# Gate and up products of one hidden tile issued in turns, contraction slice by slice

**Trace summary.** The page is one execution under the profiler, slowest core; times in us unless marked ns, Lnnn a source line. Parts: engine busy times, 40 slices in busy tenths (PEclk is TensorE's granted clock), DMA queues, the critical chain, the costliest instruction groups (busy, mean ns, idle before and its releaser), DMA issues.

```text
span 706.5 us, 8892 instructions
## 1 busy us (share of the span) xinstructions
PE 683.0 (97%) x3237; PEld 559.9 (79%) x3244; DVE 378.6 (54%) x492; ACT 202.2 (29%) x311; POOL 23.1 (3%) x35
## 2 busy tenths in 40 slices
PE   5899999999999999999999999999999999999993
PEld 3688888788887888878888788878888788887793
DVE  3487643845258261763527553483616726185448
ACT  4364322224221241213322142212422124121230
POOL 1110001000010000100001000100001000010010
PEclk9799999999999999999999999999999999999998
DMA  7375100032001220030100310002100200003001
GB/s 248 135 282 175 63 7 0 1 120 67 2 0 45 74 67 0 0 119 3 63 0 0 119 62 5 0 21 98 66 1 0 85 34 2 1 0 120 2 1 60
DMA packets 21419, 37.91 MB, mean 54 GB/s; under 512 B 6642, under 2 KB 7682, under 8 KB 21138
## 3 DMA queue, kind: packets, MB, share of 16 engines
q1 hardware_dynamic: 20834, 36.64, 15.1%
q10 hardware_dynamic: 464, 0.85, 0.4%
q0 software_dynamic: 96, 0.05, 0.1%
HBM read 29.15 MB, written 8.39 MB: 53 GB/s over the span
## 4 chain that ended last, share of the span: by engine, by line
PE 93%; DVE 3%; issue 3%; POOL 1%; ACT 0%; DVEq 0%; POOLq 0%
PE bank L384 46%; PE acc L384 22%; PE bank L423 5%; PE bank L422 5%; PE bank L421 5%; PE bank L348 4%; PE bank L453 3%; DVE per_token L773 1%; DVE per_token L781 1%; DVE h L789 0%; PE bank L594 0%; DVE h L791 0%; DVE xc L926 0%; DVE q L794 0%; PE bank L591 0%
## 5 line engine op out<-in xcount | busy, mean ns | idle before, releaser
L384 PE MATMUL bank<-y_hi,ffn 128*128 128x512 f32 x704 | 277.1, 394 | 8.1 <-POOL flags L953 7.5
L384 PE MATMUL bank<-y_lo,ffn 128*128 128x512 f32 x704 | 275.4, 391 | 0.0
L384 PEld LDWEIGHTS bank<-y_hi,ffn 128*128 128x128 f32 x704 | 133.1, 189 | 37.4 <-issue 9.1
L384 PEld LDWEIGHTS bank<-y_lo,ffn 128*128 128x128 f32 x704 | 133.0, 189 | 27.7
L384 PE MATMUL acc<-hid_hi,ffn 128*128 128x512 f32 x348 | 136.0, 391 | 0.0
L384 PE MATMUL acc<-hid_lo,ffn 128*128 128x512 f32 x348 | 135.4, 389 | 0.0
L732 DVE SCALAR_TENSOR_TENSOR hid<-bank,vecs,gated 128x512 f32<-128x512 f32 x88 | 65.3, 742 | 104.3 <-PE bank L384 104.1
L645 ACT ACTIVATE hid_hi<-hid 128x512 fp32r<-128x512 f32 x88 | 55.6, 632 | 187.1 <-DVE hid L732 184.1
L636 ACT ACTIVATE gated<-bank,vecs 128x512 f32<-128x512 f32 x88 | 60.6, 688 | 140.6 <-PE bank L384 140.5
L738 DVE TENSOR_TENSOR hid_lo<-hid,hid_hi 128x512 fp32r<-128x512 f32 x88 | 60.9, 692 | 65.7 <-ACT hid_hi L645 65.7
L773 DVE TENSOR_REDUCE per_token<-h 128x512 f32<-128x2048 f32 (+2 forms) x10 | 31.0, 3097 | 88.4 <-ACT h L649 88.4
(11 more groups left out here) (121 smaller groups left out, 558.0 us busy)
## 6 DMA issues: line engine op xcount, KB each, us to landing
xr<-x_rows SPq DMA_DIRECT2D x8, 1024.0 KB, 5.2
xc<-x_cols SPq DMA_DIRECT2D x32, 256.0 KB, 3.6
out<-xc SPq DMA_DIRECT2D x28, 256.0 KB, 2.0
xc<-ffn_w SPq DMA_DIRECT2D x4, 768.0 KB, 4.4
w_stage<-ffn_w SPq DMA_DIRECT2D x3, 768.0 KB, 5.8
h<-ffn_w SPq DMA_DIRECT2D x3, 768.0 KB, 4.9
per_token<-qw_t SPq DMA_DIRECT2D x1, 1024.0 KB, 7.4
w_stage<-w_t SPq DMA_DIRECT2D x1, 1024.0 KB, 7.6
```

Of the source, the lines that this page charges most:

```text
L384: mm = pe.matmul(psum, lhs[k][exact], part if exact else part.bitcast(F32), start=first and k == 0 and part is hi[k], stop=last and k == n ...
```

**Starting point.**

| | before |
|---|---|
| time, median of 3 runs (lowest to highest) | 707.93 us (707.29 to 707.94) |
| the profiled execution: its time, its span | 708.69 us, 706.5 us |
| TensorE matmul busy | 683.0 us (97% of the span) |
| TensorE weight load busy (overlaps matmul) | 559.9 us (79%) |
| VectorE busy | 378.6 us (54%) |
| ScalarE busy | 202.2 us (29%) |
| granted TensorE clock, mean | 0.989 |
| gate and up matmuls, as the page lists them | 704 with the high part of y (mean 394 ns), 704 with the low part (mean 391 ns) |

**Task.**

```python
y = einsum('bct,bcd->bdt', x, mix_weights[idx])      # mix, 64 x 64 per batch
g = einsum('th,ih->ti', y, gate_w) * gate_s          # 512 -> 1408
u = einsum('th,ih->ti', y, up_w) * up_s              # 512 -> 1408
x1 = x + einsum('ti,hi->th', silu(g) * u, down_w) * down_s
h = x1 @ W.T + adapter(x1) * scaling                 # low-rank adapter per batch
out = x1 + (quantise(h) @ ternary(weight).T + bias)
```

**Modification.**

`gate` and `up` become one function. For each slice and each part of y it issues the gate matmul and then the up matmul. A tile's matmuls are the same in number, shape and operands; the two banks now alternate. The waits are the same too, but both stand ahead of the tile's first matmul, where the wait for up's bank stood ahead of the first up matmul.

```diff
-            def gate(i, exact, ready=None):
-
-                a, b = 2 * (i % 2), 2 * (i % 2) + 1
-                split_products(bank[a][:], [weight(i, 0, k) for k in range(KD)], ys_hi, ys_lo, exact,
-                               True, True, ready).then_inc(gate_done, 1)
-                return a, b
-
-            def up(i, b, exact):
-                split_products(bank[b][:], [weight(i, 1, k) for k in range(KD)], ys_hi, ys_lo, exact,
-                               True, True).then_inc(up_done, 1)
+            def gate_up(i, exact, ready=None):
+
+                gate, up = bank[2 * (i % 2)], bank[2 * (i % 2) + 1]
+                for k in range(KD):
+                    if ready is not None:
+                        pe.wait_ge(ready, k + 1)
+                    for part in (ys_hi[k], ys_lo[k]):
+                        for which, psum, done in ((0, gate, gate_done), (1, up, up_done)):
+                            mm = pe.matmul(psum[:], weight(i, which, k)[exact], part if exact else part.bitcast(F32),
+                                           start=k == 0 and part is ys_hi[k],
+                                           stop=k == KD - 1 and part is ys_lo[k])
+                            if k == KD - 1 and part is ys_lo[k]:
+                                mm.then_inc(done, 1)
...
                     elif i > 1:
                         pe.wait_ge(silu_done, n + i - 1)
-                    a, b = gate(i, exact)
-
                     if i == H_AT:
                         pe.wait_ge(h_out, (c - 1) * KD + 4)
...
                     elif i > 1:
                         pe.wait_ge(hid_done, n + i - 1)
-                    up(i, b, exact)
+                    gate_up(i, exact)
...
-                        a, b = gate(i, exact, y_lo_done if i == 0 else None)
-                        up(i, b, exact)
+                        gate_up(i, exact, y_lo_done if i == 0 else None)
```

More of the change, by code:

```diff
@@ L375, in mix, with split_products @@
                     mm.then_inc(mix_done, 1)
-            def split_products(psum, lhs, hi, lo, exact, first, last, ready=None):
+            def split_products(psum, lhs, hi, lo, exact, first, last):
                 n = len(lhs)
                 for k in range(n):
-                    if ready is not None:
-                        pe.wait_ge(ready, k + 1)
                     for part in (hi[k], lo[k]):
```

**Estimate beforehand.** TensorE, busy for 97% of the span, was taken to bound the kernel. 707.9 + 7.0 (tile 3, seven chunks) + 0.2 (tile 7) = 715.1 us, range 712.8 to 717.2 us.

**Outcome.** Slower: a run takes 1.1% more time than it did.

The changed kernel takes 714.89 us (median of 4 runs, 714.49 to 717.21) beside 707.76 us for the kernel before (707.29 to 707.94): 7.1 us more, ratio 1.0109 with a 95% interval of 1.0086 to 1.0131. The ratio agrees with the means of the runs, 715.37 and 707.69 us; one run of 717.21 us brings these to 7.7 us apart. The span of the profiled execution went from 706.5 to 712.7 us, the mean granted clock from 0.989 to 0.988.

The account below looks back on a forecast made before the run.

Parts of the forecast that it names:

- What a chunk loses: Tile 3's first matmul waits for ScalarE's last h copy: at least 0.80 us, about 1.0 us, 7.0 us in seven chunks.
- the restart: At tile 3, the signal and first weight load, no longer hidden, bring the loss from 0.80 to about 1.0 us.
- Nothing takes it up: After tile 3 in the seven chunks, TensorE has no idle time to absorb the 7.0 us.
- Tile 7: VectorE's second read ends at 308.30, gate starts at 308.31 anyway: 0 to 0.1 us a chunk, 0 to 0.7 in all.
- The order itself: Gate and up matmuls in turns: same count, same pace, so nothing expected from the new order.
- one of its two grounds: Quantised product, sharing no weights, also takes 0.227 us a matmul; the other ground: every matmul loads its weights anyway.
- The way to the other side: Shared moving operand or alternating banks give 0.213 us a matmul, 19 us back, near 696 us; faster by over 0.2%: 0.04.
- The later silu: Silu begins about 1.6 us later in a tile, but its product is needed only two tiles on.

**Why the prediction was right.**

**Cause.** The slowdown comes from one wait that moved ahead of work that used to hide it. The last h tile is written to the PSUM bank that up of tile 3 uses next, and ScalarE must first copy it out. Before, 8 gate matmuls (1.8 us), which go to another bank, ran in the meantime. With gate and up in turns, the second matmul of the tile needs that bank, and the wait stands ahead of the first. Moving this wait alone in the kernel before, with the order of the matmuls untouched, made 715.50 us beside 708.11 us (ratio 1.0108); the whole change made 714.89 us beside 707.76 us (1.0109). Putting gate ahead of the wait in tile 3 alone, with the new order in the other 81 of 88 tiles, gave 707.91 us, ratio 0.9998 (0.9989 to 1.0008).

**What a chunk loses.** Forecast was 1.0 us per chunk, from a copy that ended 0.80 us after the tile's old start plus some for the signal and the first weight load, in seven chunks 7.0 us. Measured, the stretch from the last h matmul to tile 3's first down matmul grew from 3.85 to 4.91 us, by 1.06 us. The copy ended 0.80 us after the tile would have started (284.53 against 283.50 + 0.23), as forecast. The rest is the restart, 0.26 us in place of the 0.2 us forecast: the first matmul came 0.14 us after the copy's end, since the weight load that had run beside the matmul before now starts 0.11 us after that end, with no earlier matmul beside it; and the 16 matmuls, start to start, took 3.74 us in place of 3.62. The Trainium skill ("TensorE: Matmul & The Clock Gate", in "Step-by-step: what each phase is for") says that TensorE pulls weight loads ahead of matmuls in flight. The trace agrees for the load without a wait (it and the last h matmul both started at 283.04); the one behind the wait stayed behind it, until 284.64.

**Nothing takes it up.** The forecast that a gap on TensorE is a loss of the whole kernel held: a chunk went from 83.24 to 84.33 us, and 7 x 1.09 = 7.6 us. The span of the profiled execution grew by less, 6.2 us, and two stretches outside the change make nearly all of the difference. The first 48 gate and up matmuls of the launch took 12.8 us, against 13.7 us before, as the engine came back to the full clock sooner after its idle time (granted clock 0.50 until 23 us in one, until 25 us in the other). With the wait alone moved, in the old order, these 48 took 13.2 us; in the two kernels with the new order outside part of tile 3, 13.4 and 13.5 us. So neither order owns the shorter start. And at the turn to the third chunk, at 170 us, the chain of before has 0.55 us of "issue", that of the changed kernel 0.02 us. Start to start, the two matmuls around it lie 0.93 us apart before and 0.41 us in the changed kernel; 0.85 us with the wait alone moved, 0.96 and 0.52 us in the two kernels with the new order outside part of tile 3. This too follows neither order, and its cause stays open. The runs' medians, 7.1 us apart, are what the forecast is held against.

**Tile 7.** The wait for VectorE's second read of the quantised product moved too, and was priced at 0 to 0.1 us a chunk, 0.2 us in the sum, because the read ended as the tile started. Tile 7 takes 3.69 us in place of 3.65, in the kernel with gate first in tile 3 as well, while the kernel with only the h wait moved has 3.65: 0.04 us, 0.3 us in seven. In the changed kernel the tile's first weight load waits 0.26 us for that read, which it did not before; no run moved this wait alone, so that the 0.04 us is its price is not shown.

**The order itself.** The forecast gave it nothing, which was right, but one of its two grounds was misread. It said that the quantised product, whose neighbours share no weights, goes at 0.227 us a matmul too, from 3.40 us for 15; there the record of the first matmul was missing, and the 3.40 us run from the first recorded start to the last end, which is 14 distances and one duration of 0.38 us: (3.40 - 0.38) / 14 = 0.216 us each, with bf16 operands, a little faster than the float32 ones. In the kernel with gate first in tile 3 all 16 are recorded, in 3.47 us, 0.217 us each. So that row didn't show that sharing is worth nothing; the changed kernel does. In turns, 16 matmuls of a tile take 3.63 us as before (0.227 us each), with the moving operand shared, the weights changing and the banks alternating. Every matmul has its weight load in either order, mean 189 ns, beside another matmul. The way to the other side, 0.213 us a matmul and 19 us back, didn't occur. The Trainium skill (same page, "Back-to-back issue gap") gives about 0.216 us for an isolated 512-column matmul at the full clock and 0.131 us for a sustained stream. The bf16 product, in a stream with a weight load for every matmul, goes at the first, the float32 matmuls in either order take 0.227 us, and no stretch here shows the second; the measured numbers stand.

**The later silu.** It now starts beside the end of up, and the product of silu and up waits 115.8 us in all for it, where it had waited 104.1 us for up. That stayed off the path, as forecast: the product is needed two tiles later, and the kernel with gate first in tile 3 alone, which keeps the later silu in 81 tiles, lost nothing.

**Sum.** 707.9 + 7 x 1.0 + 0.2 = 715.1 us was forecast; 7 x 1.06 + 7 x 0.04 = 7.7 us is what the traces give, 7.1 us what the medians give, 7.7 us what the means give (one run of 717.21 us lifts them). The traces have the restart at tile 3 at 0.06 us a chunk more than forecast.

**What to carry to other kernels.**

When two products are interleaved, their waits merge at the earlier place if both are put ahead of the first matmul; look for the one that used to be hidden behind the first product and price it as the gap to the reader's end plus the restart of the engine. What stands ahead of such a wait hides it matmul by matmul: with all 8 gate matmuls ahead the loss was gone, with 4 ahead it was about 0.9 us in the whole kernel in place of 7.1 us. So an interleaved order can be kept if the few tiles behind a bank's late reader keep independent work ahead. And before reordering for shared operands, check whether the distance between matmuls differs at all between stretches that share and stretches that don't, and take it from start to start: the length of a row divided by its count hid a difference of 0.01 us here, because a record was missing.

**What the runs showed of the hardware that was not expected.**

A wait that exposes only the weight load is cheap: with the copy ending 0.11 us after the fourth gate matmul had started, TensorE's matmul row shows no idle time, and the tile grew by 0.08 us. The time at half clock after TensorE's idle stretch at the start (7.5 and 7.2 us) differs by execution: the granted clock was still 0.50 in the whole of the stretch from 24 to 25 us in the kernel before, and already 1.00 there in the changed one, with the idle time ending at 20.5 and 20.3 us. The quantised product with bf16 operands goes at 0.216 us a matmul, the float32 products at 0.227 us, both 128 x 512 and at the full granted clock.
